# Spectral bias as three bf16 rows in PSUM, the state matrix after the scan's preparation, and x moved by batches

## The edit

Four edits. (1) The bias row is halved and split in three bf16 rows (on partitions 0, 32 and 64 of a 65-row operand that is otherwise zero); a matmul with a matrix of ones puts it in PSUM ahead of the four matmuls of each half batch, and one VectorE operation adds PSUM to x. The 0.5 goes into `m_op`. (2) The state matrix is computed after the last batch of the scan's preparation; TensorE and VectorE wait for that phase's loads (`in_sem`) later than before. (3) x is loaded by batches: batch 0 ahead of the constants, 1 to 3 behind the first phase's weights. (4) x is stored by batches during the last phase.

```diff
+        def load_x(sp, b):
+            sp.dma_start(x_sb[:, b * S:(b + 1) * S].rearrange("p (i d) -> p i d", d=D),
+                         t["x"][b * S:(b + 1) * S, :].rearrange("(i p) d -> p i d", p=P)).then_inc(x_in[b], 16)
+        def store_x(sp, b):
+            sp.dma_start(out[b * S:(b + 1) * S, :].rearrange("(i p) d -> p i d", p=P),
+                         x_sb[:, b * S:(b + 1) * S].rearrange("p (i d) -> p i d", d=D)).then_inc(stored, 16)
...
-                norm_dve(dve, 0, norm_sm, link, causal)
-                norm_stats(dve, 1, norm_sm, link)
+                def own_stats(b):
+                    if tag == "ffn0":
+                        dve.wait_ge(x_in[b], 16)
+                    norm_stats(dve, b, norm_sm, link)
+                own_stats(0)
+                norm_apply(dve, 0, norm_sm, causal)
+                own_stats(1)
...
                     sp.dma_start(dst, t[name]).then_inc(weights_in, 16)
+                if tag == "ffn0":
+                    for b in range(1, B):
+                        load_x(sp, b)
...
         def spectral(tag):
-                sp.dma_start(bias, t["spec_bias"].partition_broadcast(P)).then_inc(in_sem, 16)
+                sp.dma_start(bias_in, t["spec_bias"]).then_inc(in_sem, 16)
+                if tag == "spec1":
+                    for b in range(B):
+                        sp.wait_ge(y_read, CPB * (b + 1))
+                        store_x(sp, b)
...
                 pe.wait_ge(m_read, 2)
+                pe.wait_ge(bias_split, 1)
                 with pe.Fori(0, B) as b:
                     turn_pe(pe, b, h_ready, ht_full, ht_ready, h_tok)
...
+                        pe.matmul(psum[:, 2 + c, :], ones_rows, bias_rows, start=True, stop=False)
                         for i in range(4):
...
-                                            start=True, stop=True)
+                                            start=False, stop=i == 3)
...
-                act.activation(m_op[:, :], psum[:, 5, 0:P], ACT.Copy, scale=1.0 / D).then_inc(m_read, 1)
+                act.activation(m_op[:, :], psum[:, 5, 0:P], ACT.Copy, scale=0.5 / D).then_inc(m_read, 1)
+                act.wait_ge(in_sem, 16 * 6)
+                act.activation(half_bias, bias_in, ACT.Copy, scale=0.5).then_inc(bias_set, 1)
+                act.wait_ge(bias_set, 3)
+                act.activation(bias_rows[0:1, :], half_bias, ACT.Copy).then_inc(bias_high, 1)
...
+                pool.memset(ones_rows, 1.0).then_inc(bias_set, 1)
+                pool.memset(bias_rows, 0.0).then_inc(bias_set, 1)
...
-                    link(dve.tensor_tensor(tmp..., psum[:, 2 + c, :]..., bias..., ALU.add))
-                    dve.scalar_tensor_tensor(seq(x_sb, b, c, CH), tmp, 0.5, seq(x_sb, b, c, CH), ALU.mult, ALU.add)\
+                    dve.tensor_tensor(seq(x_sb, b, c, CH), seq(x_sb, b, c, CH), psum[:, 2 + c, :], ALU.add)\
                        .then_inc(y_read, 1)
...
                 norm_dve(dve, 0, sm, link, False)
-                dve.wait_ge(in_sem, 16 * 6)
+                dve.wait_ge(bias_high, 1)
+                link(dve.tensor_tensor(bias_rest, half_bias, bias_rows[0:1, :], ALU.subtract))
+                link(dve.tensor_copy(bias_mid, bias_rest))
+                dve.tensor_copy(bias_rows[32:33, :], bias_mid)
+                dve.tensor_tensor(bias_rows[64:65, :], bias_rest, bias_mid, ALU.subtract).then_inc(bias_split, 1)
                 with dve.Fori(0, B - 1) as b:
...
         def ssm(tag):
             def pe_prep(pe):
-                pe.wait_ge(in_sem, 64)
                 with pe.Fori(0, B) as b:
                     turn_pe(pe, b, h_ready, ht_full, ht_ready, h_tok)
+                    pe.wait_ge(in_sem, 64)
...
             def act_prep(act):
-                act.wait_ge(in_sem, 64)
-                link(act.activation(a_f, a_log, ACT.Tanh, scale=0.5 / (5.0 + 1e-8)))
-                act.activation(a_f, a_f, ACT.Exp, scale=10.0).then_inc(a_exp, 1)
+                act.activation(route[:, 0, 0, :], pow_e[:, :], ACT.Tanh)
...
+                act.wait_ge(in_sem, 64)
+                link(act.activation(a_f, a_log, ACT.Tanh, scale=0.5 / (5.0 + 1e-8)))
+                act.activation(a_f, a_f, ACT.Exp, scale=10.0).then_inc(a_exp, 1)
...
             def dve_prep(dve):
-                dve.wait_ge(a_exp, 1)
-                link(dve.tensor_scalar(a_f, a_f, -1.0, None, ALU.mult))
-                dve.tensor_scalar(a16_f, a_f, 1.0 / 16.0, None, ALU.mult).then_inc(a_done, 1)
...
                 norm_dve(dve, 0, sm, link, False)
+                dve.wait_ge(in_sem, 64)
...
                 steps(B - 1)
+                dve.wait_ge(a_exp, 1)
+                link(dve.tensor_scalar(a_f, a_f, -1.0, None, ALU.mult))
+                dve.tensor_scalar(a16_f, a_f, 1.0 / 16.0, None, ALU.mult).then_inc(a_done, 1)
...
         def begin(eng):
-            eng.wait_ge(x_in, 16)
...
-            sp.dma_start(x_sb[:, :].rearrange("p (i d) -> p i d", d=D), t["x"].rearrange("(i p) d -> p i d", p=P))\
-              .then_inc(x_in, 16)
+            load_x(sp, 0)
...
-            sp.wait_ge(x_final, 1)
-            sp.dma_start(out.rearrange("(i p) d -> p i d", p=P), x_sb[:, :].rearrange("p (i d) -> p i d", d=D))\
-              .then_inc(stored, 16)
-            sp.wait_ge(stored, 16)
+            sp.wait_ge(stored, 16 * B)
...
-        "spec_bias": a["c_bias"],
+        "spec_bias": np.tile(a["c_bias"], 4)[None, :],
```

More of the change, by code:

```diff
@@ L184, in macaron_kernel @@
         w2 = k_words[:, 6144:8192].rearrange("p (e k d) -> p e k d", e=E_N, k=2)
-        phase_free, phase_ended, consts_in, x_in, consts_set, x_final, stored = signals(
-            "all", "phase_free phase_ended consts_in x_in consts_set x_final stored")
+        phase_free, phase_ended, consts_in, consts_set, stored, x_in0, x_in1, x_in2, x_in3 = signals(
+            "all", "phase_free phase_ended consts_in consts_set stored x_in0 x_in1 x_in2 x_in3")
+        x_in = (x_in0, x_in1, x_in2, x_in3)
+        def load_x(sp, b):
[4 more added lines that the diff above has]
+                         x_sb[:, b * S:(b + 1) * S].rearrange("p (i d) -> p i d", d=D)).then_inc(stored, 16)
         e_flat = e_t[:, :, :, :].rearrange("p a s t -> p (a s t)")
@@ L434, in prep_dve @@
                     if c == 1 and b + 2 < B:
-                        norm_stats(dve, b + 2, norm_sm, link)
+                        own_stats(b + 2)
                     rest(i)
@@ L1058, in spectral @@
         def spectral(tag):
-            (var_ready, stats_ready, h_ready, ht_full, ht_ready, y_full, y_read, d_link, in_sem, m_full, m_read) = signals(
-                "spec", "var_ready stats_ready h_ready ht_full ht_ready y_full y_read d_link in_sem m_full m_read")
+            (var_ready, stats_ready, h_ready, ht_full, ht_ready, y_full, y_read, d_link, in_sem, m_full, m_read,
+             bias_set, bias_high, bias_split) = signals(
+                "spec", "var_ready stats_ready h_ready ht_full ht_ready y_full y_read d_link in_sem m_full m_read "
+                "bias_set bias_high bias_split")
             sm = (var_ready, stats_ready, h_ready, ht_full, ht_ready)
             cs, sn, nsn, wr, wi, p1, p2 = (work[:, i // 4, (i % 4) * P:(i % 4 + 1) * P] for i in range(7))
-            bias = work[:, 2, 0:P]
+            ones_rows = work[0:65, 3, 0:P // 2].bitcast(BF16)
+            bias_rows = work[0:65, 3, P // 2:P // 2 + CH // 2].bitcast(BF16)
+            bias_in, half_bias, bias_rest = work[0:1, 4, :], work[0:1, 5, :], work[0:1, 2, :]
+            bias_mid = o_t[0:1, 0, 0:CH // 2].bitcast(BF16)
             loads = [(cs, "dft_cos"), (sn, "dft_sin"), (nsn, "dft_nsin"), (wr, "w_real"), (wi, "w_imag")]
@@ L1110, in add @@
                     dve.wait_ge(y_full, CPB * b + c + 1)
[L1111 to L1115, removed]
-                    dve.scalar_tensor_tensor(seq(x_sb, b, c, CH), tmp, 0.5, seq(x_sb, b, c, CH), ALU.mult, ALU.add)\
+                    dve.tensor_tensor(seq(x_sb, b, c, CH), seq(x_sb, b, c, CH), psum[:, 2 + c, :], ALU.add)\
                        .then_inc(y_read, 1)
                 norm_dve(dve, 0, sm, link, False)
-                dve.wait_ge(in_sem, 16 * 6)
+                dve.wait_ge(bias_high, 1)
[3 more added lines that the diff above has]
+                dve.tensor_tensor(bias_rows[64:65, :], bias_rest, bias_mid, ALU.subtract).then_inc(bias_split, 1)
                 with dve.Fori(0, B - 1) as b:
-                    link.at(2 + b * (2 + CPB))
+                    link.at(4 + b * 2)
                     norm_stats(dve, b + 1, sm, link)
@@ L1126, in dve_ @@
                     add(b, 1)
-                link.at(2 + (B - 1) * (2 + CPB))
                 for c in range(CPB):
@@ L1179, in act_prep @@
                 link = Chain(act, a_link)
-                act.wait_ge(in_sem, 64)
-                link(act.activation(a_f, a_log, ACT.Tanh, scale=0.5 / (5.0 + 1e-8)))
-                act.activation(a_f, a_f, ACT.Exp, scale=10.0).then_inc(a_exp, 1)
```

(18 more changed lines are left out.)

## The program it belongs to

```python
x = x + 0.5 * ffn(layernorm(x))            # grouped attention, then 8 experts: phase ffn0
x = x + ssm(layernorm(x))                  # phase ssm
x = x + 0.5 * ffn(layernorm(x))            # phase ffn1
x = x + 0.5 * spectral(layernorm(x))       # phase spec0
x = x + ring_attention(layernorm(x))       # phase ring
x = x + 0.5 * spectral(layernorm(x))       # phase spec1

def spectral(x):
    return real(ifft(fft(x, axis=-1) @ w)) + bias

def ssm(x):
    dt = soft_clamp(softplus(x @ Wdt.T + bdt), 0.001, 0.1, 0.5)
    Bp, Cp = x @ WB.T, x @ WC.T
    A = -exp(soft_clamp(A_log, -5.0, 5.0, 0.5))      # the state matrix, 128 x 16
    dA = exp(soft_clamp(dt[..., None] * A, -8.0, 8.0, 0.5))
    # per step: h = dA * h + dt * Bp * x; y = h . Cp + Dp * x
```

## The kernel as it stood

| what | value |
|---|---|
| median of 3 runs | 3378.0 us |
| profiled execution, its own time | 3376.43 us |
| its span in the profile | 3374.7 us |
| PE (TensorE matmul) busy | 2950.0 us, 87% |
| DVE (VectorE) busy | 2407.9 us, 71% |
| ACT (ScalarE) busy | 1733.6 us, 51% |
| POOL (GpSimd) busy | 403.7 us, 12% |
| mean granted TensorE clock | 0.924 |

### Profiler output for the unedited kernel

One profiled execution on the slowest core, in us unless ns is written; L12 is line 12 of the kernel. 1 busy time (PEld: TensorE's weight loads), 2 busy tenths in 40 slices (PEclk: granted clock), 3 DMA queues, 4 the chain that ended last, 5 costly groups with the idle time before them and its releaser, 6 DMA issues.

```text
span 3374.7 us, 46707 instructions
## 1 busy us (share of the span) xinstructions
PE 2950.0 (87%) x16728; PEld 1315.7 (39%) x16728; DVE 2407.9 (71%) x4819; ACT 1733.6 (51%) x2366; POOL 403.7 (12%) x583
## 2 busy tenths in 40 slices
PE   3799999799993788559999989999649999999995
PEld 1334444366661222223444435666422333333324
DVE  6888888255555999688888844555648888888874
ACT  1266666533224888324666663332134777777772
POOL 2011111100000233211111110000000000000001
PEclk8699999899996899778999999999867999999997
DMA  4310110000000000140111000000060111111001
GB/s 107 93 28 19 28 28 10 1 1 0 0 1 11 0 1 1 28 127 27 28 28 28 19 1 1 0 0 1 17 157 26 29 34 34 32 27 26 19 6 30
DMA packets 65389, 88.52 MB, mean 26 GB/s; under 512 B 11448, under 2 KB 41784, under 8 KB 64440
## 3 DMA queue, kind: packets, MB, share of 16 engines
q1 hardware_dynamic: 65192, 85.93, 10.3%
HBM read 59.94 MB, written 22.54 MB: 24 GB/s over the span
## 4 chain that ended last, share of the span: by engine, by line
PE 46%; DVE 6%; issue 3%; ACT 2%; SPq 2%; DMA 1%; POOL 1%; DVEq 0%; POOLq 0%; ACTq 0%
PE psum L553 11%; PE psum L678 11%; PE psum L658 10%; PE psum L854 6%; PE psum L843 3%; DVE m_max L575 1%; ACT e_t L772 1%; PE psum L549 1%; PE psum L687 1%; SPq L495 1%; DMA k_dram<-k_parts 1%; DVE q_stack L1376 1%; PE psum L269 1%; PE psum L1025 1%; DVE h_tok L237 1%
## 5 line engine op out<-in xcount | busy, mean ns | idle before, releaser
L575 DVE TENSOR_REDUCE m_max<-psum 128x4 f32<-128x512 f32 (+4 forms) x2304 | 1389.7, 654 | 260.8 <-PE psum L553 248.8
L772 ACT ACTIVATE e_t<-psum 128x1024 f32<-128x1024 f32 (+3 forms) x1280 | 1077.1, 893 | 538.2 <-PE psum L658 534.8
L553 PE MATMUL psum<-k_stack,q_stack 96*128 96x512 bf16 (+3 forms) x3328 | 812.6, 320 | 10.7 <-DVE m_max L575 6.4
L658 PE MATMUL psum<-q_stack,k_stack 120*128 120x512 bf16 (+4 forms) x2560 | 661.7, 349 | 5.8 <-ACT e_t L772 3.5
L678 PE MATMUL psum<-e_t,v_all 128*9 128x512 f32 (+3 forms) x5120 | 589.2, 532 | 12.4 <-POOL e_t L795 10.9
L553 PEld LDWEIGHTS psum<-k_stack,q_stack 96*128 96x128 bf16 x3328 | 269.2, 99 | 643.4 <-DVE m_max L575 408.3
L854 PE MATMUL psum<-h_t,k_stack 128*128 128x512 f32 x1024 | 465.3, 598 | 7.9 <-DVE e_t L942 7.9
L983 ACT ACTIVATE e_t<-psum 128x512 f32<-128x512 f32 x256 | 152.0, 597 | 496.6 <-PE psum L854 496.5
L942 DVE TENSOR_TENSOR e_t<-e_t,psum 128x512 f32<-128x512 f32 x256 | 175.1, 686 | 288.4 <-ACT e_t L983 286.8
L658 PEld LDWEIGHTS psum<-q_stack,k_stack 97*128 97x128 bf16 (+1 forms) x2560 | 232.1, 98 | 214.2 <-ACT e_t L772 37.7
L795 POOL TENSOR_SCALAR_AFFINE_SELECT e_t<-e_t 128x512 f32<-128x512 f32 x256 | 162.4, 634 | 925.6 <-ACT e_t L772 925.6
(11 more groups left out here) (176 smaller groups left out, 2103.4 us busy)
## 6 DMA issues: line engine op xcount, KB each, us to landing
q_stack<-q_dram SPq DMA_DIRECT2D x144, 192.0 KB
q_dram<-q_parts SPq DMA_DIRECT2D x120, 128.0 KB, 2.4
k_stack<-k_dram SPq DMA_DIRECT2D x48, 192.0 KB
k_stack<-k_dram SPq DMA_DIRECT2D x96, 48.0 KB
k_stack<-in_w SPq DMA_DIRECT2D x2, 2048.0 KB, 8.5
k_dram<-k_parts SPq DMA_DIRECT2D x24, 128.0 KB
q_stack<-m_t SPq DMA_DIRECT2D x128, 24.0 KB
q_stack<-in_zero_rows SPq DMA_DIRECT2D x3, 768.0 KB
```

Of the source, the lines that this page charges most:

```text
L553: ins = pe.matmul(psum[:, bank, o0:o0 + w], q_stack[0:SROWS, head, q0:q0 + P], k_stack[0:SROWS, k_head, k0:k0 + w], start=not diagonal, st ...
L575: dve.tensor_reduce(dst, src, AX.X, ALU.max).then_inc(score_free, 1)
L658: ins = pe.matmul(psum[:, 3 + 2 * p + j, off:CH], k_stack[0:rows, k_head, kt * P:(kt + 1) * P], q_stack[0:rows, head, q0:(h + 1) * CH], st ...
L772: act.activation(e_t[:, k % 2, 2 * p:2 * p + 2, off:CH], psum[:, 3 + 2 * p:5 + 2 * p, off:CH], ACT.Exp).then_inc(e_ready, 1)
```

## Timing with the edit

The edit saved 0.5% of the run time.

The changed kernel takes 3360.75 us (median of 5 runs, 3356.09 to 3361.88), against 3376.75 us for the kernel before in the same comparison: 16.0 us less, a ratio of 0.995 with a 95% interval of 0.9935 to 0.9964. The profiled execution of it was the fastest of the five (3356.09 us, span 3354.3 us), so its trace shows 20.4 us less than the trace of before, and about 4.7 us of that are not in the median.

The account below looks back on a forecast made before the run. The prediction took the serial chain at start, end and three phase entries to count, with TensorE-held attention unchanged: 4.6 + 8.8 + 6.3 - 1.2 = 18.5 us off 3378.0 gives 3359.5 us, 3353 to 3367 in 8 of 10 cases.

Parts of the forecast that it names:

- The start: Kernel's start: a quarter of x ahead should cost little of the first constant's 5.51 us issue; 4.6 us off.
- The end: Last addition to span's end, 10.4 us: a quarter of the store, without the phase change, needs about 4.1; 6.3 off.
- The scan: Scan's phase entry: statistics freed from selector rows and state matrix start some 9.2 us earlier; net 8.8 us off.
- the two scalings put at its end: End of the scan's preparation: the moved scalings put about 0.4 us back.
- the loads hidden behind the first norm: Scan's phase entry: loads end about when the first norm does, so they hide.
- The spectral phases: Both spectral phases: saved additions against the bias's split and matmuls; net 0.6 us lost per phase, 1.2 for both.
- the split of the bias: Spectral phase entry: two ScalarE copies and four one-row VectorE operations in series ahead of the transposes; some 2.8 us lost.
- a trip gains: Spectral loop: only the second half's saved 0.69 us VectorE operation counts; about 2.1 us off over three trips.
- the last additions: End of a spectral phase: one VectorE operation fewer at the last addition; 0.7 us off.
- A lower granted clock: Over 2950 us of matmuls: granted clock (0.924) falls by 1%, costing some 29 us, giving 3389; slower by over 0.2%: 0.03.

## Review

### Why the prediction was right in sum and wrong in one term

The measured outcome is 16.0 us less, from 3376.75 to 3360.75 us. Its main cause is that the kernel's start and its end wait for a quarter of x and no longer for all of it: with that alone put into the old kernel it took 3364.11 us against 3377.02, 12.9 us less, 5.9 of them at the start and 6.7 at the end by the trace. The scan's part alone gave 3.3 us and the spectral part alone 0.9. The three sum to 17.1, which is the measured 16.0 within the spread of the runs. The forecast was 3359.5 us, and 18.5 us less than before.

**The start, forecast at 4.6 us less, measured 5.9.** The mechanism was right: VectorE's first statistics waited for the last constant, whose issue stood behind a load of 2 MB that held the sequencer for 5.51 us. All of x was there only at about 11.1 us, so the statistics could not have begun much earlier even with the constant in time. With a quarter of x ahead, that issue took 0.56 us, 4.95 less. I had allowed for 0.9 us of the hold-up to stay; next to none did. The first load's own issue became 0.4 us shorter, and the statistics followed the last constant's issue after 3.1 us in place of 3.6.

**The end, forecast at 6.3 us less, measured 6.7.** The forecast was that only the last quarter of the store would be waited for, without a phase change ahead of it. From the last addition to the end were 10.37 us and are now 3.67; the last quarter lands 3.2 us after its issue, where the whole took 8.7. The three earlier stores ran beside the last phase, which took 39.89 us with them in the old kernel and 39.76 without. This was right.

**The scan, forecast at 8.8 us less, measured 2.9 in the trace and 3.3 alone.** This is the step that failed. The forecast was that the first statistics, which no longer wait for the loads and the state matrix, bring all of their 9.2 us through the preparation, less 0.4 for the two scalings put at its end. In the trace the opening and preparation took 3.1 us less, and the scalings behind them gave 0.2 back. What it said of the start held to 0.1 us: statistics 9.2 us earlier, the loads hidden behind the first norm (a wait of 0.18 us remained), the two scalings at the end for some 0.2 us. But it counted only what left the path and what was moved on it, and did not ask what ScalarE's loop takes for granted at its entry. Before the change, the Exp of the state matrix stood ahead of the loop, and a Tanh that needs the same function table ends each trip, so the first copy of a trip found the table in place both ways. The change moved that Exp behind the loop and left a small Tanh ahead of it, which another table (the one in use from the phase before, as it runs without a load) can serve as well. Now the table at the loop's entry is not the one at its back edge, and ScalarE reloads it for 1.283 us at the head of every trip, in front of the copy that TensorE waits for. With that Tanh replaced by an Exp the reload was gone from the loop, the opening and preparation took 78.9 us in place of 86.0 (89.1 before the change), and the kernel 3353.31 us, 23.7 less than before. The four reloads cost 7.0 us and not 5.1: TensorE waited 5.2 us longer for the copies, and in the first and the third trip it ran more of the work behind them at 1.2 GHz (1.2 and 0.9 us longer; the granted clock of the third trip was 0.56 with the reload and 0.62 without).

The Trainium skill, "ScalarE: Activation LUTs", section "Table sets: the hidden batching unit", says that exp and tanh come in one set and that tanh is also in the set of sigmoid; it names "exp(x) then tanh(x)" as one load. That agrees with the traces: no load stands between the tanh at the end of a trip and the exponential of the next. The figure of the same page's section "What ACT_TABLE_LOAD costs" for the load, about 1283 ns, is what the traces show; the load started within 0.02 us of the end of the activation before it, and the next activation within 0.02 us of the load's end, so the drain of some 1380 ns that the page adds to a switch is not seen here, and the measured 1.283 us stands. The Trainium skill, "ScalarE activation tables: per-element evaluation and per-set limits", section "Table sets in the compiler and the runtime", says that the loads are placed block by block; a reload at the head of the loop's body, ahead of a mere copy, agrees with that.

**The spectral phases, forecast 1.2 us slower, measured 0.9 faster, which is no shown difference** (the interval runs from 4.7 us faster to 1.7 slower, so it does not exclude the forecast either). The forecast was that three trips of a phase and its last batch each save one addition, and that the split of the bias delays the entry. The shape was right: a trip gains, the entry loses. The terms were off, by the second phase of the trace of the old kernel with the spectral part alone. The transposes came 1.9 us later after the opening (11.7 in place of 9.8), where 2.8 had been forecast. The split itself was sized too low: between the end of the operator's copy and the transposes lie 3.8 us in place of 0.3, which is 3.5 more and not 2.8. What makes up for it is that TensorE waits for the bias's load, which is now a single row of 2 KB, and starts its first matmuls 1.6 us earlier (3.8 us behind the first statistics against 5.4). Only 1.4 us of the 1.9 reached VectorE's loop, as the first addition there is one operation and no longer two. A trip gains 0.85 us and not 0.7, since the wait between the two operations went with them, but two trips pass it on and not three: the last transposes come 0.3 us earlier. Behind them the last additions gained 0.2 us and not 0.7 (6.10 us from the last transposes to the last addition's end, against 6.32), with the two bias matmuls of 0.60 and 0.63 us now ahead of them. Together the phase is 0.5 us shorter, 39.22 against 39.76.

**The size of the sum** was good by luck, because its errors cancel: 1.3 at the start, 0.4 at the end and 2.1 in the spectral phases were forecast too small, 5.9 in the scan too large. **A lower granted clock, named as the strongest way to end slower,** did not come about: the mean was 0.924 before and 0.927 after, and the three attention stretches became 0.5 to 1.2 us shorter.

What stays open: the profiled execution was 4.7 us faster than the median of its kernel. Its second spectral phase was 1.8 us shorter than the same operations in another trace, which the clock explains nearly whole (the last 26 matmuls in 3.48 us at a granted clock of 1.00, against 5.12 at 0.73); its ring attention was 1.2 us shorter than in all five other traces; for that and the rest no cause is shown.

### What to carry to other kernels

A large transfer that everybody waits for at the start or the end is worth cutting even where the engines are busy for 87% of the span: 12.9 us of a 3377 us kernel lay in two waits. Whoever moves a ScalarE function out of a loop's entry should look at which table the loop then finds there and which one its last function leaves; the two should be the same, and one small operation of the right function ahead of the loop, in time in which the engine idles, makes them so. In a loop through several engines an operation saved ahead of a wait for another engine may only lengthen that wait: of the two VectorE operations that each trip of the spectral phase saves, the first only raised VectorE's wait for GpSimd from 0.29 us to 1.12, and the second shortened the trip.

### What the runs showed of the hardware

- Behind a load of 2 MB the next issue of SyncE's queue took 5.51 us; behind one of 512 KB it took 0.56. Three of 512 KB in a row took 3.91 us to issue, and the issue behind them 1.89.
- The table load of an Exp that stands first behind a change of phase ran before that change was over: at 1000.3 us, 7.6 us ahead of its Exp, which made it free. The load at the head of the loop did not run ahead in the first trip: it began at 1015.92 us, when the wait for TensorE's transposes was over.
- The same 26 matmuls of the last batch took 3.48 us in one execution and 5.12 in another, at a granted clock of 1.00 and 0.73; a third, whose kernel differs from the first by the small Exp only, had 5.04 at 0.72. In a phase of 40 us that is larger than the whole gain of the spectral part, so one trace of it cannot tell the two kernels apart.
- Operations on one partition with 512 elements cost VectorE what they cost on 128 partitions: 0.68 us for a 1x512 f32 subtraction, 0.69 us for 128x512.
